# Inverting the unit triangular blocks of a gated delta rule by Gauss steps instead of by merging levels

## The diff under test

- All five levels' pairs are made first. Each `pairs(l)` is issued in four quarters, with a norm transpose or half of a gate or value product between quarters. `take_pairs` transposes the level's matrix on VectorE, scales it, and keeps it in `LL`, side by side with the other levels' ones.
- Then `eliminate(l, h)` takes level l: one product of the level's matrix (spread into block-diagonal form `Qd`) with all matrices right of it in `LL`, and VectorE subtracts it from them. The right operand is 128, 128, 96, 64 and 32 columns wide at levels 0 to 4. Cells go in two halves, each in two quarters with a PSUM bank of its own. There are 5 such products, each of 64 matmuls of 128 x 32 weights, where there were 9 of 64 with 32 columns.
- The diagonal comes last, near pairs before the elimination. Gates 2 and 3, norms 4 to 7 and the value transposes move to the pairs. A half of a projection stands behind each `eliminate`.
- GpSimd's scaling of 128 x 2048 is issued as four instructions of 128 x 512.

The loads of `dec`, their order and their waits in the program stay as they are: among them, the load of level 3 is issued after the load of the next group's gate weights, which waits for `gate_added` of all four gates.

```diff
+            def by_head(out, a, b):
+                for h in range(SLOTS):
+                    v = slice(h * T, (h + 1) * T)
+                    last = nc.gpsimd.tensor_tensor(out[:, v], a[:, v], b[:, v], ALU.mult)
+                return last
...
-                    nc.gpsimd.tensor_tensor(KQ[k % 2][:, 0, :], KT[:, :], d, ALU.mult).then_inc(scaled, 1)
+                    by_head(KQ[k % 2][:, 0, :], KT[:, :], d).then_inc(scaled, 1)
...
-                def spread_r(l):
...
+                def spread_q(l, h):
+                    act.wait_ge(Q_turned, 2 * (SMALL * grp + l) + h + 1)
                     for j in range(NEARS):
-                        last = nc.scalar.activation(Bd[k % 2][near(j), :, near(j)], Bc[l][near(j), :, :], ACT.Copy)
-                    last.then_inc(Bd_spread, 1)
+                        last = nc.scalar.activation(Qd[near(j), eight(h), near(j)], Rc[near(j), eight(h), :], ACT.Copy)
+                    last.then_inc(Q_spread, 1)
...
+                def eliminate(l, h):
+
+                    pe.wait_ge(Q_spread, 2 * (SMALL * grp + l) + h + 1)
                     if l:
-                        pe.wait_ge(T_ready, SMALL * grp + l)
...
+                        pe.wait_ge(p_taken, 4 * (SMALL * grp + l - 1) + 2 * (h + 1))
+                    else:
+                        pe.wait_ge(pairs_taken, SMALL * (grp + 1))
+                    levels = slice(l, SMALL) if l else slice(0, SMALL - 1)
+                    wide = NEAR * (levels.stop - levels.start)
+                    for q in range(2):
+                        x, units = ("p", grp, l, h, q), product_units(h)[q]
+                        pe.wait_ge(*units.free(x))
+                        for i in range(TPB):
+                            t = EIGHT * h + TPB * q + i
+                            for j in range(NEARS):
+                                out = units.tile(x)[near(j), i * wide:(i + 1) * wide]
+                                last = mm(out.rearrange("p (w n) -> p w n", n=NEAR), Qd[:, t, near(j)],
+                                          LL[:, levels, t, :])
+                        last.then_inc(units.written, 1)
...
                 norm(3)
-                gates(3)
-                norm(4)
-                norm(5)
+                for l in range(SMALL):
+                    pairs(l, 0)
+                    if l < SLOTS:
+                        norm(SLOTS + l)
+                    pairs(l, 1)
+                    if l < 2:
+                        gates(2 + l, 0)
+                    elif l < SLOTS:
+                        turn_values(2 * (l - 2))
+                    pairs(l, 2)
+                    if l < 2:
+                        gates(2 + l, 1)
+                    elif l < SLOTS:
+                        turn_values(2 * (l - 2) + 1)
+                    pairs(l, 3)
                 diagonal()
-                pairs(0)
-                norm(6)
-                norm(7)
-                pairs(1)
+                near_pairs(0)
+                near_pairs(1)
+                if more:
+                    pe.wait_ge(w_loaded, 48 * (grp + 2))
                 for l in range(SMALL):
-                    merge_a(l)
...
+                    eliminate(l, 0)
+                    if more and l < SLOTS:
+                        project_part(l, grp + 1, 0)
+                    eliminate(l, 1)
+                    if more and l < SLOTS:
+                        project_part(l, grp + 1, 1)
                 far_pairs(0)
                 far_pairs(1)
                 join_a()
-                if more:
-                    project(SLOTS - 1, grp + 1)
                 join_b()
...
+                    nc.vector.transpose(bank[:, :], flat(Bc[l][:, :, :])).then_inc(b_turned, 1)
...
+                def take_products(l, h):
+
+                    last = SMALL if l else SMALL - 1
+                    width = NEAR * (last - l)
+                    k = 2 * (SMALL * grp + l) + h
+                    for q in range(2):
+                        dve.wait_ge(*product_units(h)[q].full(("p", grp, l, h, q)))
+                        if l == SMALL - 1:
+                            subtract(l, h, q, slice(l, SMALL), width).then_inc(p_taken, 1)
+                        else:
+                            subtract(l, h, q, slice(l, l + 1), width).then_inc(L_taken, 1)
+                    if l < SMALL - 1:
+                        dve.wait_ge(L_taken, 4 * ((SMALL - 1) * grp + l) + 2 * (h + 1))
+                        nc.vector.transpose(flat(Rc[:, eight(h), :]), flat(LL[:, l, eight(h), :])).then_inc(Q_turned, 1)
+                        for q in range(2):
+                            subtract(l, h, q, slice(l + 1, last), width).then_inc(p_taken, 1)
...
-                add_gates(2)
                 if grp:
                     add_out(grp - 1, TPB - 1)
-                add_gates(3)
...
-                take_diagonal()
                 take_pairs(0)
+                add_gates(2)
                 scale_q(2)
                 take_pairs(1)
+                add_gates(3)
+                scale_q(3)
+                take_pairs(2)
+                take_values(0)
+                take_values(1)
+                scale_q(4)
+                take_pairs(3)
+                take_values(2)
+                take_values(3)
+                scale_q(5)
+                take_pairs(4)
+                scale_q(6)
+                take_diagonal()
                 for l in range(SMALL):
-                    take_a(l)
-                    take_b(l)
...
+                    for h in range(2):
+                        take_products(l, h)
+                    if more and l:
+                        conv(l - 1, grp + 1)
+                turn_inverse()
+                take_join()
```

More of the change, by code:

```diff
@@ L340, in delta_block @@
         Bc = [sb(f"Bc{l}", [P, CELLS, NEAR]) for l in range(SMALL)]
-        Bd = [sb(f"Bd{j}", [P, CELLS, P]) for j in range(2)]
+        Qd = sb("Qd", [P, CELLS, P])
+        LL = sb("LL", [P, SMALL, CELLS, NEAR])
         Aqc = sb("Aqc", [P, CELLS, NEAR])
-        Tc = sb("Tc", [P, CELLS, NEAR])
+        Tc = LL[:, SMALL - 1, :, :]
         Rc = sb("Rc", [P, CELLS, NEAR])
@@ L456, in q_units @@
             for g in range(GROUPS):
-                order += [(("diag", g), (diag_ready, g + 1))]
-                order += [(("pairs", g, l), (pairs_ready, SMALL * g + l + 1)) for l in range(SMALL)]
+                order += [(("pairs", g, l), (pairs_taken, SMALL * g + l + 1)) for l in range(SMALL)]
+                order += [(("diag", g), (diag_ready, g + 2))]
                 order += [(("near", g, h), (near_pairs_ready, 2 * g + h + 1)) for h in range(2)]
@@ L462, in q_units, with product @@
             return order
+        def product(g, l, h, q):
+            return ("p", g, l, h, q), (p_taken, 4 * (SMALL * g + l) + 2 * h + q + 1)
         def y_units():
@@ L467, in y_units @@
                 order += [(("gate", g, b), (gate_added, TPB * g + b + 1)) for b in range(1, TPB, 2)]
-                order += [(("a", g, l), (y_ready, (SMALL + 1) * g + l + 1)) for l in range(SMALL + 1)]
+                order += [product(g, l, 0, 0) for l in range(SMALL)]
+                order += [(("join", g), (join_y_ready, g + 1))]
                 order += [(("far", g, h), (far_y_ready, 2 * g + h + 1)) for h in range(2)]
@@ L476, in d_units @@
                 order += [(("gate", g, b), (gate_added, TPB * g + b + 1)) for b in range(0, TPB, 2)]
-                order += [(("t", g, l), (T_ready, SMALL * g + l + 1)) for l in range(1, SMALL)]
+                order += [product(g, l, 0, 1) for l in range(SMALL)]
                 order += [(("join", g), (tm_joined, g + 1))]
@@ L485, in t_units @@
                 order += [(("norm", g, m), (squared, 2 * SLOTS * g + m + 1)) for m in range(0, 2 * SLOTS, 2)]
+                order += [product(g, l, 1, 0) for l in range(SMALL)]
                 order += [(("join", g), (r_joined, g + 1))]
@@ L500, in z_units @@
                 order += [(("norm", g, m), (squared, 2 * SLOTS * g + m + 1)) for m in range(1, 2 * SLOTS, 2)]
+                order += [product(g, l, 1, 1) for l in range(SMALL)]
                 order += [turn(g, c) for c in range(TPB - 1)]
@@ L546, in gate_units, with product_units, eight @@
             return DU if b % 2 == 0 else YU
+        def product_units(h):
+            return (YU, DU) if h == 0 else (TU, ZU)
+        def eight(h):
+            return slice(EIGHT * h, EIGHT * (h + 1))
         def norm_units(m):
@@ L769, in silu_gates, with spread_r @@
                     nc.scalar.activation(v, v, ACT.Silu).then_inc(gate_done, 1)
[L771 to L775, removed]
-                    for j in range(NEARS):
-                        last = nc.scalar.activation(Bd[k % 2][near(j), :, near(j)], Bc[l][near(j), :, :], ACT.Copy)
-                    last.then_inc(Bd_spread, 1)
-                def spread_r(l):
-                    s = 1 << l
-                    act.wait_ge(R_ready, SMALL * grp + l + 1)
-                    if grp and l == 0:
```

(154 more changed lines are left out.)

67 lines of the change are left out of this document (30 added, 37 removed).

## The program it belongs to

```python
def step(S, inp):
    qt, kt, vt, gt, bt = inp
    S = S * jnp.exp(gt)[..., None]
    err = jnp.einsum('bhk,bhkv->bhv', kt, S)
    delta = bt[..., None] * (vt - err)
    S = S + kt[..., None] * delta[:, :, None, :]
    ot = jnp.einsum('bhk,bhkv->bhv', qt, S)
    return (S, ot)
...
y = o * jax.nn.silu(gate)
y = y * jax.lax.rsqrt(jnp.mean(y * y, -1, keepdims=True) + EPS) * norm_w
return y.reshape(B, T, H * DV) @ Wo
```

## Where the time went without the edit

| what | before |
|---|---|
| time, median of 3 runs | 1138.69 us |
| the profiled execution's own time | 1128.73 us |
| its span, slowest of 8 cores (core 3) | 1126.9 us |
| spans of the 8 cores | 1112.5 to 1126.9 us |
| TensorE matmuls busy | 911.4 us (81%) |
| VectorE busy | 527.2 us (47%) |
| ScalarE busy | 469.1 us (42%) |
| GpSimd busy | 325.4 us (29%) |
| head group 1 (of 0 to 3), about | 200 to 345 us |

### Its profile

One profiled execution on the slowest core, in us unless ns is written; L12 is line 12 of the kernel. 1 busy time (PEld: TensorE's weight loads), 2 busy tenths in 40 slices (PEclk: granted clock), 3 DMA queues, 4 the chain that ended last, 5 costly groups with the idle time before them and its releaser, 6 DMA issues. The chain is left out here.

```text
span 1126.9 us, 29286 instructions; the slowest of 8 cores (1112.5 to 1126.9 us)
## 1 busy us (share of the span) xinstructions
PE 911.4 (81%) x12602; PEld 638.3 (57%) x12602; DVE 527.2 (47%) x1095; ACT 469.1 (42%) x1203; POOL 325.4 (29%) x191
## 2 busy tenths in 40 slices
PE   5675689856897558995567799984999899998998
PEld 3244477544775536764467556552556466666665
DVE  5854328554385434475322323246885333335333
ACT  2555365453654536455353321121885343333111
POOL 0547242563425634056343100016530000000000
PEclk9786789967999667897568989996999999999999
DMA  4264212432124321204220131403560004000341
GB/s 118 84 191 140 92 32 69 137 122 84 32 76 125 131 77 40 75 1 139 74 77 1 28 113 57 128 1 112 141 198 2 0 17 140 1 0 20 100 120 49
DMA packets 56080, 88.63 MB, mean 79 GB/s; under 512 B 6320, under 2 KB 25104, under 8 KB 55952
## 3 DMA queue, kind: packets, MB, share of 16 engines
q1 hardware_dynamic: 55680, 86.50, 24.5%
q10 hardware_dynamic: 272, 0.26, 0.1%
HBM read 82.56 MB, written 4.19 MB: 77 GB/s over the span
## 5 line engine op out<-in xcount | busy, mean ns | idle before, releaser
L640 POOL TENSOR_TENSOR KQ<-KT,dec 128x2048 f32<-128x2048 f32 x28 | 131.3, 4690 | 100.7 <-PE bankQ L907 62.5
L907 PE MATMUL bankP<-XT,W 128*128 128x512 f32 x192 | 109.0, 697 | 20.1 <-DVE VT L1262 11.2
L907 PE MATMUL bankQ<-KQ 128*32 128x32 f32 (+2 forms) x2944 | 68.5, 230 | 47.7 <-issue 46.9
L907 PEld LDWEIGHTS bankQ<-KQ 128*32 128x32 f32 (+1 forms) x2944 | 61.0, 139 | 53.1 <-issue 51.3
L789 ACT ACTIVATE R<-Rc 32x256 f32<-32x256 f32 (+1 forms) x80 | 36.8, 460 | 101.4 <-DVE Rc L1391 100.6
L1713 PE MATMUL e_bank_d<-e_dn,e_hT 128*128 128x256 f32 (+1 forms) x288 | 77.1, 398 | 0.0
L907 PEld LDWEIGHTS bankP<-XT,W 128*128 128x128 f32 x192 | 37.8, 218 | 60.9 <-issue 28.8
L1752 ACT ACTIVATE e_sg<-e_bank_g 128x512 f32<-128x512 f32 (+1 forms) x36 | 17.6, 490 | 121.8 <-PE e_bank_g L1699 121.8
L1764 DVE TENSOR_TENSOR e_hT<-e_sg,e_bank_u 128x512 f32<-128x512 f32 (+2 forms) x54 | 27.2, 508 | 82.7 <-PE e_bank_u L1699 69.0
L1713 PEld LDWEIGHTS e_bank_d<-e_dn,e_hT 128*128 128x128 f32 (+1 forms) x288 | 50.0, 188 | 26.1 <-issue 21.6
L907 PE MATMUL bankY<-Tc,Bd 128*32 128x32 f32 x2048 | 30.9, 225 | 38.3 <-issue 38.3
(11 more groups left out here) (305 smaller groups left out, 2038.0 us busy)
## 6 DMA issues: line engine op xcount, KB each, us to landing
dec<-decay SPq DMA_DIRECT2D x144, 256.0 KB
e_gu<-in_L_ffn_gate_up SPq DMA_DIRECT2D x18, 368.0 KB, 3.0
e_gu<-in_L_ffn_gate_up SPq DMA_DIRECT2D x9, 512.0 KB, 4.6
e_dn<-in_L_ffn_down SPq DMA_DIRECT2D x36, 128.0 KB, 3.4
l_W<-in_L_ffn_kv_wT SPq DMA_DIRECT2D x8, 512.0 KB, 10.1
decay<-KQ SPq DMA_DIRECT2D x9, 256.0 KB, 2.1
W<-in_L_attn_Wv SPq DMA_DIRECT2D x4, 512.0 KB, 4.8
W<-in_L_attn_Wk SPq DMA_DIRECT2D x4, 512.0 KB, 6.5
```

Of the source, the lines that this page charges most:

```text
L640: nc.gpsimd.tensor_tensor(KQ[k % 2][:, 0, :], KT[:, :], d, ALU.mult).then_inc(scaled, 1)
L907: return nc.tensor.matmul(out, lhsT, rhs, start=first, stop=last)
```

## A guess before measuring

No engine is full; serial hand-overs bound the kernel. Groups 0 to 2 lose about 2 us each and the last gains about 8, in sum -2 us: 1136 us, range 1106 to 1164 us.

## On the chip

Run time went up by 3.2%.

| what | before | after |
|---|---|---|
| time, median of 4 runs | 1134.84 us | 1170.34 us |
| lowest and highest | 1130.17 to 1138.89 us | 1168.68 to 1175.54 us |
| ratio to before, 95% interval | | 1.0322 (1.026 to 1.0384) |
| the profiled execution's own time | 1128.73 us | 1175.54 us |
| span, slowest core | 1126.9 us (core 3) | 1173.7 us (core 7) |

The change makes the kernel 3.2% slower, about 36 us. (In the later comparisons a few executions of every kernel had one die slowed; medians and ranges there include them, the ratios leave them out.)

The account below looks back on a forecast made before the run.

Parts of the forecast that it names:

- the serial time ahead of the elimination: Group 1, first gate addition to diagonal: all pairs come first, paced by decay loads and GpSimd; 57 us (206 to 263).
- 4 us more to the last transpose of the inverse: Group 1's last transpose at 293 us against 288.9 before; with 2 us saved, groups 0 to 2 lose about 2 each.
- the start of level 3's scaling: Group 1: last gate addition at about 226 us, behind level 1's pairs, so level 3's scaling at 237 instead of 232.9.
- the chain from there to the diagonal: Group 1: norm 7, GpSimd's norms and levels 4 to 6 follow level 3's scaling, ending at about 263; 26 us.
- The elimination: Five levels behind the pairs at 6 us each (subtractions, half transpose, spread, half product, waits): 30 us.
- The lower clock as the way to slower: Sparse pairs keep TensorE's clock low through wide products, 3.4 us a half, 8 us more a group: 1169; slower overall 0.33.
- The last group: Group 3 has no gate load to wait for and no projections between the levels; it gains about 8 us.
- The saving of 2 us a group in the joins: Between groups: one projection of 2 us leaves the joins, so groups 0 to 2 lose only about 2 us each.

## Looking back

### Why the prediction was wrong

The forecast was 1136 us, no change, with 1106 to 1164 us as the range. The kernel took 1170.34 us against 1134.84, 3.2% slower.

**The main cause.** The load of level 3's decay (the factors by which GpSimd and VectorE scale the keys and queries of that level) is issued behind the next group's gate weights, and these wait for the last of four gate additions. The change moved that addition behind level 1's pairs, and at the same time made the whole elimination wait for the pairs of every level. With the load put ahead of the gate weights, and nothing else, the changed kernel took 1137.02 us, 1.0014 times the kernel before (0.9974 to 1.0053): 35 us less, the whole loss by the times. In the traces it takes back 33.7 of the 46.4 us that the four groups had lost together. It isn't the only edit that helps: with the load left late and GpSimd's query norms moved behind level 6's scaling, the kernel took 1144.07 us, 28 us less. Both act on one serial stretch, in which the late load is the costliest item. A longer delay of the same load put into the kernel before (13.7 us in group 1 on core 3) cost it 0.4% (interval -0.05% to 0.8%). In that order level 3's pairs are taken 20.7 us behind the start of their scaling (232.87 to 253.54 us in group 1), and with the delay they were taken only 2.7 us later. The delay needs the new order to hurt.

**The failed step: the serial time ahead of the elimination, sized at 57 us (206 to 263), measured at 64.6 (220.45 to 285.02)** (from the group's first gate addition to the taking of the diagonal, group 1 on core 3). The mechanism, all pairs first and a late load on their path, was foreseen; its two terms were too small, by 3.3 and 4.3 us, and the elimination behind them by 3.5. What group 1 gave was also taken for groups 0 and 2: 4 us more to the last transpose of the inverse, where the mean of the cores shows 21, 16 and 14 us in groups 0 to 2. In group 0 the last gate addition moved by 19 us, not by 10.

**Its first term: the start of level 3's scaling, 31 us forecast, 34.3 measured.** The scaling was put at 237 us where the kernel before has it at 232.9, that is 4 us later. It came 7.4 us later than before. The last gate addition stood at 21.4 us instead of 20, and the decay was there 12.8 us later, not 11. The comparison with the kernel before, which itself waited 2.03 us for that load, also hid what the late load costs the new order: with the load put ahead, the scaling starts 23.9 us behind the first gate addition. So the order of the loads costs 10.4 us in that group, and 11 to 12 us in each of groups 0 to 2 on the mean of the cores (101.0, 98.2 and 97.6 us against 88.7, 86.6 and 87.0).

**Its second term: the chain from there to the diagonal, 26 us forecast, 30.3 measured** (254.75 to 285.02). The elements were named, norm 7, the norms, level 4 to 6, but the scalings of levels 3 to 5 took 6.0 and twice 5.4 us where 4.5 was used. Of this the split into four instructions explains 0.4 us a scaling: four of 512 columns take 4.97 us undisturbed where one of 2048 took 4.54. The rest, 1.0 us at level 3 and 0.9 in the other two together, goes with VectorE scaling queries beside it. The undivided one met that too: in the kernel before, level 2's took 5.57 us when VectorE began just ahead of it. The forecast doesn't say how much of its 26 us stood for the wait for level 6's load; it was 5.0 us. That these steps are on the path is shown by the run with GpSimd's query norms moved behind level 6: 28 us off the changed kernel.

**The elimination: 30 us forecast, 33.5 measured.** Six microseconds a level was right: from the first subtraction at 289.69 to the last transpose at 318.48 it is 28.8 us. The 4.7 us ahead of it were missed. The second half of the near pairs needs the bank that the diagonal is read from, so it starts at 285.9, when VectorE has copied the diagonal into `Aqc`, and the first product only behind that. Both ran near the lower level of the clock, 0.50 from 285.0 to 287.8 us and 0.54 from there to 289.5. TensorE's timeline on core 3, from there:

```profile
285.89 1.97 PE L917 MATMUL bankQ<-KQ 128*64 128x64 f32 x32 [2.33 <-DVE Aqc L1365]
287.79 1.82 PE L917 MATMUL bankY<-LL,Qd 128*32 128x128 f32 x32
289.44 1.05 PE L917 MATMUL bankD<-LL,Qd 128*32 128x128 f32 x32
290.41 1.12 PE L917 MATMUL bankP<-XT,W 128*128 128x512 f32 x2
291.47 1.08 PE L917 MATMUL bankT<-LL,Qd 128*32 128x128 f32 x32
```

**The lower clock as the way to slower, 1169 us.** The rival that the sparse pairs would keep TensorE at its lower level through the wide products, 8 us more a group, gave a number next to the measured one, but that is luck: the time went elsewhere. It asked for wide products of 3.4 us a half. TensorE was in fact near its lower level in the pairs, 0.56, but a half took 1.82 + 1.05 us once, and 1.08 + 1.06 us from the second half on; in the elimination the mean clock was 0.93. The first quarter's excess, 0.8 us, is all that this shows in the products. With the load put ahead, the elimination took 33.2 us against 33.5, though the kernel was 35 us faster.

**The last group: 8 us of gain forecast, 5 measured** on the mean of the cores (82.8 to 77.8 us), and only 0.3 us on core 3. It has no gate addition to wait for, and was the sign that the elimination pays where nothing holds it up: in it, diagonal to last transpose took 25.0 us on core 3. **The saving of 2 us a group in the joins** is there on the mean of the cores, though unevenly: from the last transpose to the next group's first gate addition it was 58.9, 58.6 and 61.8 us before and 58.8, 57.4 and 57.9 after. In group 1 of core 3 alone nothing is seen of it (58.4 us before, 58.7 after).

**In sum for group 1 on core 3:** the last transpose was forecast 4 us later than before, and came 15.1 us later (98.0 against 82.9 us behind the first gate addition). Of the 11 us between them, 3.3 are the start of level 3's scaling, 4.3 the chain of scalings, 3.5 the elimination with its start. But with the load put ahead the same group took 85.4 us (213.77 to 299.20), so the late load costs 12.6 of the 15.1 us: the scaling starts 10.4 us earlier and the rest follows more tightly.

The new order isn't a loss by itself: with the load put ahead and the norms moved behind, it took 1125.89 us, 0.9906 of the kernel before (0.9864 to 0.9949).

### What to carry to other kernels

When work is reordered, follow what the moved steps release, the loads above all: an addition that nobody waits for on the engines may hold back a load that has nothing to do with it, only because that load is issued later in the same program. A change that turns an interleaved chain into "all of the first part, then all of the second" takes the slack from every step of the first part, as GpSimd's turn from waiting for TensorE to being waited for shows here. Costs that were hidden before (a late load, norms between two scalings) then come to light, so size each against the chain as it could be, not against the kernel before, which had its own waits in the same place.

### What the runs showed of the hardware

GpSimd and VectorE hold each other up when both scale. Before, VectorE's query scaling of 128 x 1024 took 4.26 us where it met GpSimd's of 128 x 2048, and 1.2 us alone. With GpSimd's in four pieces, VectorE's took 2.23 us in that place, and GpSimd's four took 6.94 us where the one had taken 4.53. The timelines of both engines on core 3, first after, then before:

```profile
219.93 6.94 POOL L651 TENSOR_TENSOR KQ<-KT,dec 128x512 f32<-128x512 f32 x4
221.29 2.23 DVE L1349 TENSOR_TENSOR KQ<-QT,dec 128x1024 f32<-128x1024 f32 x1 [0.15 <-issue]
```

```profile
205.48 4.53 POOL L640 TENSOR_TENSOR KQ<-KT,dec 128x2048 f32<-128x2048 f32 x1
206.83 4.26 DVE L1332 TENSOR_TENSOR KQ<-QT,dec 128x1024 f32<-128x1024 f32 x1 [0.15 <-issue]
```

The Trainium skill, page "SBUF — State Buffer", section "SBUF: two separate sides", says that the two engines share one port pair by an exclusive lock, which the first holds for its whole instruction. By that rule VectorE's operation with two operands in SBUF waits for the rest of GpSimd's long one, and the trace agrees: it ended at 211.09, 1.1 us behind GpSimd's end at 210.01. Splitting moves part of the wait from VectorE to GpSimd. Where GpSimd is on the path this looks like a bad trade, but the gain or loss of the split by itself was not run.

Products with 32 columns of weights, for the four blocks of partitions, run side by side also at 128 columns. In the elimination 16 such products (32 records) took 1.08 us (at 291.47 in TensorE's rows above), while one product of 512 columns with 128 columns of weights (2 records) took 1.12 us (at 290.41), both at a granted clock of 1.00. At that pace, 0.28 us for 128 columns, sixteen one after another would take about 4.5 us (an estimate from these rows), so about four ran at once. With 32 columns, 16 products took 0.46 us at a granted clock of 1.00; four times the columns cost 2.3 times the time.

```profile
312.80 0.46 PE L917 MATMUL bankY<-LL,Qd 128*32 128x32 f32 x32
```
